# Moving the split of the weights and the transposes of the shifts in a pipelined attention

### What does this kernel compute?

```python
scale = DIM_HEAD ** (-0.5)
qn = layernorm(x, ln_q_g, ln_q_b)
q = qn @ Wq * scale
kv = media @ Wkv                       # media: the context, (4, 1601, 128)
k, v = jnp.split(kv, 2, axis=-1)
q, k, v = (split_heads(q), split_heads(k), split_heads(v))
sim = jnp.einsum('bhid,bhjd->bhij', q, k)
sim = jnp.where(media_mask[:, None, None, :], sim, neg_inf)
attn = jax.nn.softmax(sim, axis=-1)
out = jnp.einsum('bhij,bhjd->bhid', attn, v)
out = out.transpose(0, 2, 1, 3).reshape(x.shape[0], x.shape[1], INNER)
x = x + jnp.tanh(attn_gate) * (out @ Wo)
...
```

### Which lines change?

The cast of the weights of pair p+2 goes from VectorE to ScalarE, behind the exponentials of tiles 8 and 9. VectorE's subtraction for their remainder goes from between the two halves of the keys to behind the negated maximum. On TensorE the transposes of the shifts come ahead of the last value product of the pair. VectorE's copy of the shifts comes ahead of the split of the value weights (pairs 1 and 3).

```diff
 # ScalarE, in pair(p), loop over k0
                         if v_tile(p, k0):
                             values(*v_tile(p, k0), MI)
+                        if p < PAIRS - 2 and k0 == 8:
+                            act.wait_ge(w_in.handle, w_in.at(i + 2))
+                            act.activation(whi[p % 2][:], wraw[:], ACT.Copy).then_inc(w_split.handle, 1)
...
 # TensorE, end of pair(p)
-                    pv(KT - 1)
                     if p < PAIRS - 1:
                         if v_tile(p, 2):
                             d, c = v_tile(p, 2)
...
                         shifts(i + 1)
+                    pv(KT - 1)
...
 # VectorE
                 def split(p):
+                    dve.wait_ge(w_in.handle, w_in.at(b * PAIRS + p))
+                    dve.tensor_copy(whi[p % 2][:], wraw[:]).then_inc(w_split.handle, 1)
+                    split_low(p)
+
+                def split_low(p):
                     s, i = p % 2, b * PAIRS + p
-                    dve.wait_ge(w_in.handle, w_in.at(i))
-                    dve.tensor_copy(whi[s][:], wraw[:]).then_inc(w_split.handle, 1)
                     dve.wait_ge(w_split.handle, w_split.at(i, 1))
                     tt(wlo[s][:], wraw[:], r32(whi[s][:]), ALU.subtract).then_inc(w_split.handle, 1)
...
                         keys(i + 1, 1 - s, 0)
-                        if p < PAIRS - 2:
-                            split(p + 2)
                         keys(i + 1, 1 - s, 1)
...
                         neg_max(i + 1)
+                    if p < PAIRS - 2:
+                        split_low(p + 2)
                     add(11)
+                    if more:
+                        shifts(i + 1, 1 - s)
                     if p in (1, 3):
                         d = p // 2 + 1
                         dve.wait_ge(v_mm.handle, v_mm.at(b * DUOS + d))
                         split_v(d + 1)
-                    if more:
-                        shifts(i + 1, 1 - s)
```

### What does the profiler show before the change?

How to read it: one execution, slowest core, us unless ns; L and a number is a source line. 1 busy time by engine, 2 the same in 40 slices (tenths; PEclk the granted TensorE clock), 3 DMA queues, 4 the chain that set the end, 5 groups by cost and what they waited for, 6 DMA issues and landing times.

```text
span 2707.4 us, 36559 instructions
## 1 busy us (share of the span) xinstructions
PE 2077.5 (77%) x11916; PEld 1470.7 (54%) x11916; DVE 1573.9 (58%) x2481; ACT 857.7 (32%) x1546; POOL 555.1 (21%) x476
## 2 busy tenths in 40 slices
PE   3888776888588877687848887768785888776887
PEld 3666555436456655543736666544364666664445
DVE  5777346653677634675377763467537767356643
ACT  2444211451244411144124441114412444120531
POOL 2544110000344411000034450100003445010000
PEclk9999887798699988789969998878996999886888
DMA  4000201001000020100110001010010000101000
GB/s 151 9 9 1 98 1 70 1 1 36 28 12 7 20 79 1 70 1 1 36 31 9 7 32 67 1 70 1 1 37 30 9 7 32 66 1 70 1 1 4
DMA packets 17917, 75.12 MB, mean 28 GB/s; under 512 B 2352, under 2 KB 10160, under 8 KB 14256
## 3 DMA queue, kind: packets, MB, share of 16 engines
q1 hardware_dynamic: 16560, 68.90, 6.9%
q10 hardware_dynamic: 1152, 3.67, 0.3%
HBM read 71.51 MB, written 1.05 MB: 27 GB/s over the span
## 4 chain that ended last, share of the span: by engine, by line
PE 62%; DVE 23%; issue 10%; ACT 3%; DMA 1%; DVEq 0%; ACTq 0%; SPq 0%; POOL 0%; POOLq 0%
PE x L658 22%; PE pv L658 17%; PE st L658 16%; PE mi L658 5%; DVE max_parts L1298 3%; DVE k_hi_lo L1186 3%; DVE w_pair_hi L1267 1%; DVE rstd_work L1186 1%; DVE prob_sums L1506 1%; ACT k_hi_lo L494 1%; PE x L677 1%; DVE cq_blocks L1561 1%; DVE q_lo_shift L1307 1%; ACT probs L530 1%; DVE rstd_work L1245 1%
## 5 line engine op out<-in xcount | busy, mean ns | idle before, releaser
L530 ACT ACTIVATE probs<-st 128x512 f32<-128x512 f32 x416 | 230.1, 596 | 467.8 <-PE st L658 466.5
L456 POOL TENSOR_TENSOR prob_sums<-prob_sums,probs 128x512 f32<-128x512 f32 x224 | 288.6, 1289 | 312.4 <-ACT probs L530 296.7
L1553 DVE TENSOR_REDUCE max_cross<-x 128x2 f32<-128x832 f32 x256 | 248.2, 1020 | 96.9 <-PE x L658 96.9
L637 ACT ACTIVATE probs<-st 128x512 f32<-128x512 f32 x416 | 225.8, 596 | 162.1 <-PE st L658 159.8
L658 PE MATMUL st<-q_hi_hi,k_hi_lo 128*128 128x256 f32 x832 | 246.2, 324 | 30.7 <-DVE q_lo_shift L1307 30.7
L1298 DVE TENSOR_REDUCE max_parts<-x 128x1 f32<-128x832 f32 x256 | 247.9, 1013 | 14.6 <-PE x L658 13.3
L658 PE MATMUL pv<-probs,v 128*64 128x256 f32 x1664 | 234.7, 408 | 3.7 <-DVE recip_sum L1313 3.7
L658 PEld LDWEIGHTS st<-q_hi_hi,k_hi_lo 128*128 128x128 f32 x832 | 170.2, 205 | 110.8 <-issue 101.5
L413 POOL TENSOR_SCALAR k_hi_rows<-probs,const_cols 64x1664 fp32r<-64x1664 f32 x16 | 26.4, 1657 | 973.4 <-DVE probs L1253 973.1
L658 PE MATMUL st<-q_lo_shift,k_hi_rows 128*128 128x256 f32 x832 | 223.5, 297 | 0.0
L658 PE MATMUL x<-k_hi_rows,q_hi 128*128 128x416 f32 x512 | 150.3, 393 | 86.5 <-DVE k_hi_lo L1186 70.3
(11 more groups left out here) (270 smaller groups left out, 4179.5 us busy)
## 6 DMA issues: line engine op xcount, KB each, us to landing
w_gate_up<-in_wgu SPq DMA_DIRECT2D x4, 3072.0 KB, 11.2
w_ff<-in_w SPq DMA_DIRECT2D x8, 1024.0 KB, 6.0
w_qk<-in_wqk SPq DMA_DIRECT2D x4, 2048.0 KB, 8.9
w_pair<-in_w SPq DMA_DIRECT2D x32, 192.0 KB, 2.3
w_down<-in_wdn SPq DMA_DIRECT2D x4, 1536.0 KB, 14.4
w_dense<-in_wd SPq DMA_DIRECT2D x4, 1024.0 KB, 11.8
mask_ints<-in_mask SPq DMA_DIRECT2D x4, 832.0 KB, 4.5
ctx_t_raw<-in_ctxT SPq DMA_DIRECT2D x4, 832.0 KB, 6.5
```

What stands on the lines that cost most here:

```text
L456: pool.tensor_tensor(acc[:, 0], acc[:, 0], prob[:, kt % 4], ALU.add).then_inc(add_pool.handle, 1)
L530: act.activation(prob[:, kt % 4], ST[kt % 2][:], ACT.Exp, scale=HD0 ** -0.5).then_inc(p_exp.handle, 1)
L637: act.activation(prob[:, n % 4], ST[n % 2][:], ACT.Exp, scale=float(HC2) ** -0.5)\
L1553: dve.tensor_reduce(mxc[:, qt, 2 * duo:2 * duo + 2, c], X[duo][:].rearrange("p (u n) -> p u n", u=2)[:, :, 0:QUART], AX.X, ALU.max).then_i ...
```

### What were the times without the change?

| what | before |
|---|---|
| median of 3 runs | 2708.63 us (2704.78 to 2711.22) |
| profiled execution: time, span | 2709.2 us, 2707.4 us |
| PE busy (matmul) | 2077.5 us, 77% |
| DVE busy | 1573.9 us, 58% |
| ACT busy | 857.7 us, 32% |
| POOL busy | 555.1 us, 21% |
| chain that ended last | PE 62%, DVE 23%, issue 10%, ACT 3% |
| granted TensorE clock, mean | 0.87 of full speed |

### Faster or slower?

Run time went down by 3.8%.

| what | before | after |
|---|---|---|
| median | 2706.82 us (2704.78 to 2711.22) | 2604.57 us (2603.79 to 2607.76), 4 runs each |
| profiled span | 2707.4 us | 2602.4 us |
| PE busy | 2077.5 us | 2044.2 us |
| DVE busy | 1573.9 us | 1520.7 us |
| ACT busy | 857.7 us | 865.8 us |

The ratio is 0.9622, 95% interval 0.9606 to 0.9639: the kernel is 3.8% faster, within 1 us of the predicted 2605.

A forecast was written before the change was run, and what follows sets the result against it. The prediction took TensorE's longest wait in a first-attention pair, for the second half of the next keys, as the main target. Keys 57, clock 30 and shifts 17 sum to 104 us saved: about 2605 us, range 2582 to 2640.

The forecast's parts named there:

- The delay of the keys: First attention, second half of next pair's keys: TensorE restarts 2.38 us earlier in six pairs, over four batches, 57 us.
- The clock: Behind the wait for the keys: if the clock stays up, 1.7 us more per pair, 40 us, 30 counted.
- The quarter that the forecast took off: Behind the wait for the keys: of 40 us from the clock staying up, only three quarters, 30 us, counted.
- The shifts: Pair's end: transposes ahead of the last value product end about 0.7 us earlier; 0.6 us counted for 28 pairs, 17 us.
- That the remainder of the weights fits into VectorE's idle time at the pair's end: Pair's end: weight remainder, fastest run 0.56 us, fits VectorE's 1.38 us idle time if GpSimd is quiet.
- the term of 0.6 us: Pair's end: gain per pair counted from transposing the shifts earlier, for 28 pairs, 17 us.
- ScalarE's cast was counted as free: ScalarE, idle stretch: the cast of the weights has slack there and costs nothing.
- The forecast way to a slower kernel: Another wait fills the gap; slow 1.55 us remainder and doubled sum delay shifts about 0.9 us, 24 times: 2730 us; slower 0.03.

The follow-up runs named there:

- the fastest kernel: The kernel after with maxima products from the third on half a step earlier, mixed with value products, and shift transposes before the last three value products: 2572.85 us.

### Why was the prediction right?

The main cause: before, VectorE did the split of the next weights between the two halves of the keys, 2.95 us long, and TensorE stood still for the second half, 2.6 us in each of 24 pairs, after which it mostly ran at a lower clock (behind 22 of the 24 waits). The change moved the split's subtraction to a place where VectorE was idle, and its cast to ScalarE. Of the 105.0 us by which the profiled spans differ, 56.8 are that wait, 33.3 are TensorE's busy time (the clock), and 16.0 are the wait for the shifts (sum 106.1).

- **The delay of the keys, forecast at 57 us: 56.8 by the trace.** TensorE's wait for them fell from 70.3 to 13.5 us in the whole program. It is the delay and not the split as such: an unused copy and subtraction of the same size put back at the old place, with the real split left at the new one, took the kernel from 2604.57 to 2700.50 us. With the cast alone put back there, TensorE waited 1.0 us in place of 0.22, and the kernel took 2624.36 us.
- **The clock, forecast at 30 us (three quarters of 40): 33.3 by the trace, 38 by experiment.** In the pair that the forecast read, the granted clock was 0.59 for 4.10 us behind the wait, and 1.00 ahead of it. With 20 useless matmuls put into each of these waits the keys came as late as before, but the clock stayed at 1.00 and the kernel before took 2672.14 instead of 2710.60 us. So it was TensorE's standing still that cost it its clock. The quarter that the forecast took off had no row behind it; the term came out 3 to 8 us too small. Why the trace gives 33 us and the filled waits 38 is open.
- **The shifts, forecast at 0.6 us in 28 pairs, 17 us: 16.0 by the trace.** TensorE's wait in a pair fell from 0.96 to 0.38 us. With the shifts alone moved, the kernel before took 2695.33 us, 12.7 less.
- **That the remainder of the weights fits into VectorE's idle time at the pair's end: right.** It took 0.56 us there (median of 558 ns, against 1548 between the keys), and the negated maximum and the transposes left room for it.
- **What the forecast left out.** It did not price VectorE's copy of the shifts moving ahead of the split of the value weights (pairs 1 and 3 of a batch). In the kernel before that order was harmless: the split's subtraction took 0.42 us, and TensorE's wait was 0.96 us in pairs with the split and without. With the late remainder ahead of it, the subtraction meets GpSimd's add and takes 1.37 us. With this one order put back, TensorE waited 1.58 us instead of 0.38 in those eight pairs, and the kernel took 2618.34 us, 10 to 14 us more (ratio 0.9660 against 0.9622). The sum came out right since the term of 0.6 us supposed, unsaid, that the copy starts as soon as the transposes are done.
- **ScalarE's cast was counted as free; it is also of no use.** With the cast on VectorE, but at the new place, the kernel took 2603.61 us. There the cast took 0.36 us instead of 1.40. The place made the difference, not the engine.

That the sum lands within 1 us of the measured time is partly luck: 104 us were forecast from 2708.63 us, while 102.3 came off the later median of 2706.82, and the terms themselves miss by up to 3.3 us.

The forecast way to a slower kernel, a slow remainder at the pair's end and another wait in the gap, did not come. TensorE waited 0.22 us in the gap, and in the pair read GpSimd's add of tile 12 started at 809.92 us, after the remainder had ended at 809.36.

### What carries over to other kernels?

When an engine's in-order list holds work with a late deadline between two steps that another engine waits for, move that work into an idle stretch of the same engine before handing it to another one, and read first which neighbour is busy there: the same cast took 0.36 or 1.40 us. Price a wait of TensorE by its length and by the clock of the stretch behind it, and test the second part by filling the wait with useless matmuls. When a place fills up, look again at the orders that used to be harmless there.

### What did the runs show of the hardware?

- **The clock.** Behind waits of 2.5 to 2.7 us the granted clock fell in most pairs, not in all: over the 9 us behind such a wait it was 0.63 to 0.81 in 22 of 24 in the kernel before, 0.67 to 0.81 in 20 of 24 both in the run with the shifts alone and in the one with the delay put back, and 1.00 in the others. Behind waits of 1.0 us it stayed at 1.00 in 24 of 24. Between its two levels, 2.4 GHz (1.00) and 1.2 GHz, a mean such as 0.59 or 0.81 is a mixture. The Trainium skill (TensorE: Matmul & The Clock Gate, Part 1) says that the clock gate's monitor runs freely, so that where the clock changes varies from run to run; that similar waits had different ends here agrees with it, though it does not prove it. The kernel after still has four such waits, which the change could not reach: 2.12 us for the keys in the seventh pair of each batch, which splits no weights. Behind all four the clock was 0.81 over 9 us; with the cast alone back between the keys the same four waits were followed by 1.00 three times and by 0.63 once.

One of these four waits in the kernel after:

```profile
874.35 0.61 PE L661 MATMUL x<-k_hi_rows,q_hi 128*128 128x416 f32 x2 [2.12 <-DVE k_hi_lo L1189]
```

One pair of the run with the shifts alone, whose wait of 2.57 us cost no clock:

```profile
805.45 0.62 PE L658 MATMUL x<-k_hi_rows,q_hi 128*128 128x416 f32 x2 [2.57 <-DVE k_hi_lo L1186]
```

```profile
805.45:809.55 4.10, 4.10 (x28) 3.06 (x28) 2.40 (x3) 1.68 (x3) 1.63 (x2) 1.00 0.00 0
```

- **VectorE beside GpSimd.** A 128x384 cast took 0.36 us where GpSimd was idle and 1.40 us in between the keys, where GpSimd's adds of 1.29 us ran back to back; the subtraction 0.56 and 1.55 us. In one pair of the kernel before, two of these adds ran beside most of the split, which VectorE worked on from 803.40 to 806.39 us:

```profile
803.28 2.70 POOL L456 TENSOR_TENSOR prob_sums<-prob_sums,probs 128x512 f32<-128x512 f32 x2 [0.23 <-POOL k_hi_rows L435]
```

The subtraction of the keys, with one operand in PSUM, took its 1.02 us in both kernels. The Trainium skill (SBUF — State Buffer, SBUF: two separate sides) describes one pair of ports that VectorE and GpSimd lock for a whole instruction; these durations agree with it, and no run here took GpSimd's adds away to show it alone.
- **Changes of width on TensorE.** Two more changes between 64-column and 128-column products came with 0.35 us more in one step (1.86 against 2.21 us), and mixing them in four steps of each pair raised PE busy by 19.4 us while the waits shrank by 14.3 us. Taking two such changes out of each pair of the fastest kernel did not lower PE busy (2038.2 and 2038.0 us, at mean clocks of 0.876 and 0.873), so no fixed price is shown. The Trainium skill (TensorEngine Tiling (Array Packing), Key Properties) says that a change of tiling mode drains TensorE; the slower step is in line with it, but no run here shows the drain itself.
